# Softmax probabilities weighted by DVE instead of POOL, in a three-attention kernel

## The edit

DVE multiplies the probabilities by the reciprocal sums itself, in the function that makes the sums, behind the reciprocal. POOL's function for it and its calls go. The multiplication, its operands and the semaphore that it raises are the same.

```diff
--- before.py
+++ after.py
@@ -943,6 +943,8 @@
                 dve.tensor_reduce(total, p, AX_X, ALU.add).then_inc(sum_done, 1)
                 dve.wait_ge(sum_done, u + 1)
                 dve.reciprocal(total, total).then_inc(recip_done, 1)
+                dve.wait_ge(recip_done, u + 1)
+                dve.tensor_tensor(p, p, total.unsqueeze(2).to_broadcast([P, unit_attn(u).heads, SEQ]), ALU.mult).then_inc(prob_ready, 1)
 
             dve.memset(mhalf[:], -0.5).then_inc(const_ready, 1)
             dve.memset(eps[:], EPS).then_inc(const_ready, 1)
@@ -1029,18 +1031,8 @@
                 xs = rows_of(norm_group(m))
                 pool.tensor_tensor(xs, xs, out_bias(m).unsqueeze(1).to_broadcast([P, TPG, D]), ALU.add).then_inc(biased, 1)
 
-            def weigh(u):
-                a = unit_attn(u)
-                pool.wait_ge(recip_done, u + 1)
-                p = prob[:, u % 2, 0:a.wide].rearrange("p (q j) -> p q j", j=SEQ)
-                pool.tensor_tensor(p, p, ssum[:, u % 2, 0:a.heads].unsqueeze(2).to_broadcast([P, a.heads, SEQ]),
-                                   ALU.mult).then_inc(prob_ready, 1)
-
             for v in STEPS:
                 for s in range(4):
-                    if s % 2:
-                        for w in scored(v, s - 1):
-                            weigh(w)
                     if (v, s) in STATS_AT:
                         root(STATS_AT[(v, s)])
                     if (v, s) in BIAS_AT:
```

## The program it belongs to

```python
def cross_attention(x, ctx, wq, wk, wv, wo, bo):     # 16 heads of 64
    ...
    sim = jnp.einsum('bihd,bjhd->bhij', q, k) * SCALE
    attn = jax.nn.softmax(sim, axis=-1)              # the change is in here
    out = jnp.einsum('bhij,bjhd->bihd', attn, v).reshape(b, n, H * DH)
    return out @ wo.T + bo
x = cross_attention(layer_norm(x), layer_norm(x), ...) + x       # "self"
x = cross_attention(layer_norm(x), context, ...) + x             # "cross"
x = geglu_ffn(layer_norm(x), ...) + x
# then the "last" attention: 8 heads of 128, queries from x, keys and values from context,
# masked softmax, output projection, + x, layer norm
```

## The kernel as it stood

| what | before |
|---|---|
| median of three runs | 254.21 us (253.78 to 254.57) |
| profiled execution | 254.23 us, span 252.2 us on the slowest core |
| busy: PE, DVE, ACT, POOL | 229.4 (91%), 169.9 (67%), 145.7 (58%), 80.0 (32%) us |
| chain that ended last | PE 66%, DVE 13%, ACT 12%, issue 4%, DMA 2%, POOL 0% |
| two `xrow` instructions (L843) | 2.31 us at 43.8, 0.60 us at 204.9 |

### Profiler output for the unedited kernel

The page is one execution under the profiler, slowest core; times in us unless marked ns, Lnnn a source line. Parts: engine busy times, 40 slices in busy tenths (PEclk is TensorE's granted clock), DMA queues, the critical chain, the costliest instruction groups (busy, mean ns, idle before and its releaser), DMA issues.

```text
span 252.2 us, 8795 instructions; the slowest of 8 cores (250.7 to 252.2 us)
## 1 busy us (share of the span) xinstructions
PE 229.4 (91%) x3844; PEld 209.4 (83%) x3844; DVE 169.9 (67%) x343; ACT 145.7 (58%) x241; POOL 80.0 (32%) x86
## 2 busy tenths in 40 slices
PE   7298989989999999999999989898999899999960
PEld 7297979979999999999999979697887788887840
DVE  2378986986956857648677644875582557587875
ACT  2264688758668757567466594439256635744430
POOL 2020755465454341330531404070441113031241
PEclk9769999999999999999999999999999999999997
DMA  5902726006004000000000000000000000000010
GB/s 123 326 20 54 222 33 141 3 4 208 5 3 166 6 3 0 5 3 1 3 3 4 3 3 3 0 3 3 3 1 3 3 0 3 0 19 9 8 37 21
DMA packets 6040, 9.16 MB, mean 36 GB/s; under 512 B 1745, under 2 KB 3793, under 8 KB 6002
## 3 DMA queue, kind: packets, MB, share of 16 engines
q1 hardware_dynamic: 6002, 8.60, 11.9%
HBM read 8.07 MB, written 0.52 MB: 34 GB/s over the span
## 4 chain that ended last, share of the span: by engine, by line
PE 66%; DVE 13%; ACT 12%; issue 4%; DMA 2%; POOL 0%; SPq 0%; POOLq 0%; DVEq 0%; ACTq 0%
PE ps_ring L202 11%; PE ps_ring L620 11%; PE ps_ring L204 9%; PE ps_ring L203 9%; PE ps_o L593 6%; PE ps_ring L562 5%; PE ps_s L536 4%; PE ps_ring L496 3%; PE ps_s L551 3%; PE ps_o L606 3%; DMA raw_a<-in_wk 2%; ACT prob L745 2%; ACT L732 2%; DVE smax L933 2%; DVE xrow L843 2%
## 5 line engine op out<-in xcount | busy, mean ns | idle before, releaser
L1036 POOL TENSOR_TENSOR prob<-prob,ssum 128x1024 f32<-128x1024 f32 (+1 forms) x24 | 38.7, 1616 | 98.7 <-DVE ssum L945 98.7
L712 ACT ACTIVATE qk<-ps_ring 128x512 f32<-128x512 f32 (+1 forms) x68 | 40.1, 592 | 18.4 <-PE ps_ring L204 17.0
L933 DVE TENSOR_REDUCE smax<-ps_s 128x16 f32<-128x1024 f32 (+1 forms) x24 | 25.0, 1044 | 16.0 <-PE ps_s L536 10.8
L712 ACT ACTIVATE ot<-ps_o 128x1024 f32<-128x1024 f32 x16 | 16.3, 1021 | 29.4 <-PE ps_o L593 29.4
L712 ACT ACTIVATE vt<-ps_ring 128x512 f32<-128x512 f32 x48 | 27.8, 596 | 4.4 <-PE ps_ring L204 3.7
L943 DVE TENSOR_REDUCE ssum<-prob 128x16 f32<-128x1024 f32 (+1 forms) x24 | 24.7, 1029 | 4.3 <-ACT prob L745 4.2
L202 PE MATMUL ps_ring<-xt_hi,w_self_lo 128*128 128x256 f32 x64 | 20.2, 316 | 6.5 <-DVE xt_lo L812 6.4
L938 DVE TENSOR_TENSOR prob<-ps_s,smax 128x1024 f32<-128x1024 f32 (+1 forms) x24 | 25.1, 1047 | 0.8
L745 ACT ACTIVATE prob<-prob 128x1024 f32<-128x1024 f32 (+1 forms) x24 | 22.0, 917 | 3.7 <-DVE prob L938 3.4
L562 PE MATMUL ps_ring<-ident,prob 128*128 128x128 f32 x160 | 22.1, 275 | 1.7 <-ACT gate_t L732 1.1
L562 PEld LDWEIGHTS ps_ring<-ident,prob 128*128 128x128 f32 x160 | 17.8, 140 | 4.3 <-issue 3.3
(11 more groups left out here) (119 smaller groups left out, 577.5 us busy)
## 6 DMA issues: line engine op xcount, KB each, us to landing
raw_a<-in_wq SPq DMA_DIRECT2D x2, 256.0 KB, 4.6
raw_a<-in_wk SPq DMA_DIRECT2D x2, 256.0 KB, 5.7
raw_a<-in_wv SPq DMA_DIRECT2D x1, 512.0 KB, 6.4
wo_self<-in_wo SPq DMA_DIRECT2D x1, 512.0 KB, 8.4
raw_b<-in_wq SPq DMA_DIRECT2D x1, 512.0 KB, 6.8
wo_cross<-in_wo SPq DMA_DIRECT2D x1, 512.0 KB, 5.9
raw_a<-in_wq SPq DMA_DIRECT2D x1, 512.0 KB, 4.8
raw_b<-in_w_geglu SPq DMA_DIRECT2D x1, 512.0 KB, 4.5
```

The source lines that it names most:

```text
L712: return act.activation(dst, src, ACT.Copy)
L933: dve.tensor_reduce(top, ps, AX_X, ALU.max).then_inc(max_done, 1)
L1036: pool.tensor_tensor(p, p, ssum[:, u % 2, 0:a.heads].unsqueeze(2).to_broadcast([P, a.heads, SEQ]), ALU.mult).then_inc(prob_ready, 1)
```

## Timing with the edit

New time over old: 1.023, so slower.

The changed kernel takes 259.90 us (median of four runs, 259.74 to 260.56) against 254.22 us: a ratio of 1.023, interval 1.0205 to 1.0254. It is slower by 5.7 us; the forecast was 1.7. The profiled span grew by 5.3 us, from 252.2 to 257.5 us. In a few runs further on (one of 260.24 us, with a granted clock of 0.94 on one die) the cores of one die are slower as a whole; the ratios leave such runs out and the medians do not, which moves a median by 0.1 us at most.

The account below looks back on a forecast made before the run. The prediction took TensorE to bound 56 to 143 us, leaving the ends to decide; 0.65 + 1.2 - 0.4 + 0.6 - 0.3, about +1.75 us, gave 255.9 us, range 254.6 to 257.2.

Parts of the forecast that it names:

- Direction and place: Whole span: slower (chance 0.78); from 56 to 143 us, nearly all TensorE, who does the weighting should not matter; the ends decide.
- the two late places: DVE at 231.65 us, before copying the last queries (+0.65 us), and in the last step, before the residual (+1.2 us).
- The wait for the last residual: Last step: two weightings go ahead of the residual that the value product at 241.92 us needs, +1.2 us.
- The step that failed: Last step to the end: PE, ACT and DVE take turns, so both late delays reach the end; no further cost counted.
- both late delays: The +0.65 us at the copy of the last queries and the +1.2 us at the last residual, both reaching the end.
- The copy of the last queries: Near 232 us: a weighting now stands between DVE's reciprocal and the copy PE waits for, +0.65 us.
- The start: Start of the kernel: about cancels; xrow gain -0.4 us, two delayed splits +0.3 us each, less 0.3 us from their shortening.
- The sum: All terms together: 0.65 + 1.2 - 0.4 + 0.6 - 0.3, about +1.75 us.
- The strongest way to a faster kernel: Start and feed-forward steps: DVE work slowed by POOL's weighting is given back, exceeding the late delays, 253.0 us; faster 0.08.

## Looking back

### Why the prediction was wrong

**The main cause.** Two of the 24 weightings (the multiplications by the reciprocal sums), those of the last two units, went on DVE ahead of the residual of the group before, an addition that PE's next value product has to wait for. PE's wait there grew from 0.78 to 2.67 us; the clock that PE was granted then fell to half, so that the work behind the wait ran slow as well. With these two put back on POOL and 22 left on DVE the kernel took 255.87 us instead of 259.90; with these two alone on DVE it took 258.08 us, where the kernel before took 254.36.

**Direction and place: right, but for one place in the middle (below).** The forecast was that the long middle, bound by PE, would not care who weighs, and that the two late places would. PE was busy for 81.00 of the 81 us from 56 to 137 us before, and for 80.62 after, while DVE's work there rose from 56.92 to 63.27 us.

**The wait for the last residual: right but small.** The step said that two weightings would delay it by 1.2 us, at 0.6 to 0.7 us each. They took 0.69 each with a short gap, and the product started 1.51 us later relative to the chain so far. The transposes ahead of it came 0.38 us earlier on the same count (0.5 was forecast), which only lengthened PE's wait: it grew by 1.89 us.

**The step that failed: that the work behind this wait keeps its length.** The prediction let both late delays reach the end and took the end itself as it stood, with no price for a slower PE. On the slowest core the clock was granted at 1.00 up to the wait, at 0.88 on average in the 2.67 us of it, and at 0.50 behind it, which is 1.2 instead of 2.4 GHz. The two value products took 1.99 and 1.98 us instead of 1.10, the transposes 1.11 instead of 0.66: 2.21 us. When PE was given needless products during the wait and DVE's order was left alone, the clock stayed at 1.00, the products took 1.10 us and the kernel 257.41 us, 2.5 us less. That is a little more than the 2.21 us, and part of it lies outside the span of the trace: where the clock holds, the time exceeds the slowest core's span by about 1.9 to 2.0 us (medians of each kernel's runs), where it falls by 2.55 us (the changed kernel) and 2.30 us (the last two weightings alone on DVE); what passes there no trace shows. The Trainium skill says of it in "TensorE: Matmul & The Clock Gate", Part 1, that "the default state is throttled, and activity releases the throttle"; the runs here agree, at 0.50 behind the idle wait and 1.00 with the wait filled.

The clock does not fall on every core, nor for equally long. In the profiled execution one of eight kept it through the same 2.67 us; of the other seven, two ran both value products slow and five only one. No run shows why they differ. The core that kept it, its value products and transposes:

```profile
245.34 1.10 PE L606 MATMUL ps_o<-vt,pt 64*64 64x128 f32 x32 [2.67 <-DVE orow L874]
246.38 0.66 PE L562 MATMUL ps_ring<-ident,prob 128*128 128x128 f32 x4
247.72 1.10 PE L606 MATMUL ps_o<-vt,pt 64*64 64x128 f32 x32 [0.69 <-ACT pt L712]
```

From the product before the wait to its last output instruction that core took 14.03 us, the others 15.17 to 16.25. The metric is the slowest core, so it takes the worst of the eight.

**The copy of the last queries: right.** A weighting of 0.69 us stands ahead of it, and 0.65 us of delay was forecast; the wait of PE there grew from 0.49 to 1.22 us, and 0.69 us were added. With that weighting moved behind the copy, and the last two on POOL, the wait was 0.49 us again.

**The start: forecast to cancel; 0.48 us were lost.** Against two splits of the normalised rows (L812), each delayed by 0.3 us behind a weighting, stood 0.4 us from two shorter xrow instructions and 0.3 us from the splits' own shortening. Counted from the reciprocal ahead of it, each split ended 0.43 us later (2.95 us instead of 2.52), with its shortening from 1.34 to 0.43 us already in that: the 0.3 us were subtracted a second time, and the delay was put too small. The xrow pair, 2.31 to 1.38 us, gave back what the first split had cost: DVE's next maxima started at 46.02 us, where they had started at 46.01. Nothing gave back the second.

**Not seen: 130 us.** A weighting stood directly ahead of such a split a third time, within the middle that was called safe, and DVE's work behind it fell back by another 0.4 us; PE, which had not waited there, stood 0.36 us for a copy, and 0.42 us were added. With the last two weightings and the three that stood ahead of a split on POOL, and the third last behind the copy of the queries, the kernel took 253.96 us against 254.21, a ratio of 0.9991 (0.9975 to 1.0006), though DVE still did 19 of the 24. So the loss is a matter of a few places, and not of DVE's load.

**The sum.** It had 1.75 us, and the span grew by 5.3 us. The clock makes 2.2 us of the difference, the start 0.6, the place at 130 us 0.4 and the late residual 0.3.

**The strongest way to a faster kernel: real, but off the path.** DVE work that POOL's weighting had slowed did come back. All twelve splits of the normalised rows (L812) took 0.43 us, where some had taken 1.34, and DVE's busy time rose by 17.2 us, not by the 27.1 us of its new weightings. The Trainium skill, "SBUF — State Buffer", "Who interferes with whom", says that DVE and GpSimd (POOL here) share a port pair by an exclusive lock and the later one blocks; the trace agrees with 1.34 us for a split that started within POOL's weighting and 0.43 us for one without it. Little of it showed in the time: at the start it went against the weightings that now stand ahead of the splits, and from 56 to 137 us DVE hardly sets the pace.

### What to carry to other kernels

Before moving work onto an engine, list what that engine does directly behind it and who waits for that; the last step deserves its own list, since nothing overlaps a delay there. Then look at what PE does during the longer wait: if it sits idle, price the work behind it at the lower clock too; here a wait of 2.67 us was enough on most cores. A move of this kind can be undone in part: here five of the 24 weightings on POOL and one copy placed first gave the old time back.

### What was not expected of the hardware

A wait of PE that grew from 0.78 to 2.67 us cost more through the clock (2.2 us on the slowest core) than through its length (1.5 us), and needless products in the wait bought that back without a change of order. The same wait halved the clock on seven cores in the profiled execution and spared one.

DVE's weighting of 128x1024 took 1.23 us where POOL was silent and 1.95 us at 42 us, where two subtractions of POOL's (1.27 and 1.71 us) overlapped it. Moving the weighting to DVE did not end the slowing beside POOL; there it fell on the weighting itself.
